# Graph attention on 16 x 1024 nodes: a step of two query tiles of one head in place of one tile of two heads, mixing matmuls of 256 columns, and mixing ahead of scores on TensorE

## The edit

A unit is now one head and all eight query tiles; a step is two query tiles of that head (t and t + 4), with q and k of the head loaded into both halves of the partitions. A mixing matmul has 256 columns (eight tiles of 32) in place of 128; the two column halves of the array take even and odd key blocks, and their two results are added later on GpSimd. There are half as many mixing matmuls, in two chunks, in the first two of a unit's four steps. In a step TensorE takes the mixing chunk first and then the scores; the output projection stays in the fourth step. Of the two row normalisations of a step one moves from GpSimd to ScalarE. The mask is a byte per element, for which q is scaled by 2^-80, and is kept for two graphs; v is loaded per head (half the bytes of a unit), and stored by head.

```diff
-    HALVES = 2
-    T = 4
-    UNITS = HALVES * PAIRS
+    T = QT // 2
+    UNITS = HEADS
...
-    CHUNKS = ((0, 11), (11, 22), (22, FJ))
-    NC = len(CHUNKS)
+    PAIRED = FJ // 2
+    CHUNKS = 2
+    CW = PAIRED // CHUNKS
...
-        v_block = sb("v_block", [P, FJ, P], F32)
-        mask = sb("mask", [P, QT, N], BF16)
+        v_block = sb("v_block", [P, 2, FJ, HD], F32)
+        mask = sb("mask", [P, 2, QT, N], U8)
...
+            def normalise(b, t):      # POOL: only the first tile of the step
+                part = prob[:, t % RING, 0, :]
+                nc.gpsimd.tensor_scalar(part, part, row_inv[:, t % RING, 0:1], 1.0, ALU.mult, ALU.mult
+                                        ).then_inc(normed[0], 1)
+            def add_odd(b, par, g):
+                until(pool, halves_kept, b, 2 * UNITS, 4 * (g + 1))
+                part = att[:, par ^ (g // PAIRS & 1), g % PAIRS, :]
+                nc.gpsimd.tensor_tensor(part, part, att_odd[:, :], ALU.add).then_inc(att_kept, 1)
...
-                for j in range(*CHUNKS[c]):
+                for j in range(c * CW, (c + 1) * CW):
                     for i in range(KB):
                         rows = slice(i * BLK, (i + 1) * BLK)
-                        for head in range(2):
-                            cols = slice(head * HD, (head + 1) * HD)
-                            last = nc.tensor.matmul(mixed[cols, i, 0:T * BLK], v_block[rows, j, cols],
-                                                    prob_t[rows, u % 2, head, j, :, :].rearrange("p t r -> p (t r)"),
-                                                    start=j == 0, stop=j == FJ - 1)
+                        for odd in range(2):
+                            cols = slice(odd * HD, (odd + 1) * HD)
+                            last = nc.tensor.matmul(mixed[cols, i, 0:QT * BLK], v_block[rows, u % 2, 2 * j + odd, :],
+                                                    prob_t[rows, u % 2, 2 * j + odd, :, :, :]
+                                                    .rearrange("p e t r -> p (e t r)"),
+                                                    start=j == 0, stop=j == PAIRED - 1)
...
-            def slot(r, t):           # PE
-                if there(r, t + AHEAD, STEPS):
-                    scores(r, t + AHEAD)
+            def slot(b, par, t):
                 u, c = t // T - 1, t % T
-                if c < NC and there(r, u, UNITS):
+                if c < CHUNKS and there(b, u, UNITS):
                     if c == 0:
-                        for o in outs_of(r, t, 1):
-                            until(pe, clipped, r, QT, o + 1)
-                    mix(r, u, c)
+                        for o in outs_of(b, t, 1):
+                            until(pe, clipped, b, QT, o + 1)
+                    mix(b, u, c)
+                if there(b, t + AHEAD, STEPS):
+                    scores(b, t + AHEAD)
...
+            def normalise(b, t):      # ACT: the second tile of the step
+                until(act, inverted, b, STEPS, t + 1)
+                part = prob[:, t % RING, 1, :]
+                nc.scalar.activation(part, part, ACT.Copy, scale=row_inv[:, t % RING, 1:2]).then_inc(normed[1], 1)
+            def keep_halves(b, par, u):
+                nc.scalar.activation(att_part(par ^ (u // UNITS & 1), u % HEADS), mixed_part(0), ACT.Copy
+                                     ).then_inc(halves_kept, 1)
+                nc.scalar.activation(odd_part(u % HEADS), mixed_part(1), ACT.Copy).then_inc(halves_kept, 1)
```

More of the change, by code:

```diff
@@ L8 @@
 I32 = mybir.dt.int32
+U8 = mybir.dt.uint8
 ALU = mybir.AluOpType
@@ L317, in attend, with outs_of, masks_of, there @@
     Z_RING = 2
-    TAIL = 26
+    TAIL = 44
     def out_slot(o):
[L321 to L328, removed]
+        return o // QT * STEPS + 39 + T * (o % QT)
+    def outs_of(b, t, shift=0):
+        return [o for o in range(-2 * QT if b is not FIRST else 0, QT)
+                if out_slot(o) + shift == t and not (isinstance(b, int) and b * QT + o < 0)]
+    def masks_of(b, t, shift=0):
+        if b is LAST:
+            return []
+        begun = not (isinstance(b, int) and b == LAST - 1)
+        return [n for n in range(QT + begun) if T * n + shift == t]
     def rounds(engine, slot):
         for t in range(-AHEAD, STEPS):
[L332 to L335, removed]
-        for t in range(STEPS + TAIL):
[L337 to L345, removed]
+            slot(FIRST, 0, t)
+        for t in range(STEPS):
+            slot(FIRST + 1, 1, t)
+        with engine.Fori(1, BATCH // 2 - 1) as r:
+            for p in range(2):
+                for t in range(STEPS):
+                    slot(r * 2 + p, p, t)
+        for t in range(STEPS):
+            slot(LAST - 1, 0, t)
+        for t in range(STEPS + TAIL):
+            slot(LAST, 1, t)
+    def there(b, n, per):
+        return not (b is FIRST and n < 0) and not (b is LAST and n >= per)
     with ExitStack() as ctx:
@@ L424, in _, with load_qk @@
         @block.sync
         def _(sp):
-            def load_qk(r, u):
-                b, half, g = r + u // UNITS, u % UNITS // PAIRS, u % PAIRS
-                until(sp, scored, r, STEPS, (u - 1) * T)
+            def load_qk(b, u, e):
+                h = u % HEADS
+                rows, of = slice(e * HD, (e + 1) * HD), slice(h % 2 * HD, (h % 2 + 1) * HD)
+                until(sp, scored, b, STEPS, (u - 1) * T)
                 sp.nop(nofuse=True)
-                sp.dma_start(q_part[:, u % 2, :, :].bitcast(F32),
-                             qk_all[one(b), g, :, QH:QL + 1, half * T * P:(half + 1) * T * P]
+                sp.dma_start(q_part[rows, u % 2, :, :].bitcast(F32),
+                             qk_all[one(b + u // UNITS), h // 2, of, QH:QL + 1, e * T * P:(e + 1) * T * P]
@@ L443, in load_v @@
                 sp.nop(nofuse=True)
[L444 to L455, removed]
+                for i in quarters:
+                    sp.dma_start(v_block[i * BLK:(i + 1) * BLK, u % 2, :, :],
+                                 v_all[one(b + u // UNITS), u % HEADS, :, :, :].rearrange("o c j d -> c (o j) d")
+                                 ).then_inc(v_in[u % 2], 16)
@@ L469, in _ @@
[L469 to L476, removed]
-            def slot(r, t):
[L479 to L492, removed]
+                sp.dma_start(rows_of(out, b + o // QT, o % QT), z[:, o % Z_RING, :]).then_inc(z_free[o % Z_RING], 16)
@@ new lines, in _ @@
+            for e in range(2):
+                load_qk(FIRST, 0, e)
+            for t in range(T):
+                for n in (t, t + T):
+                    sp.dma_start(adj_first[:, n * N:(n + 1) * N], rows_of(adj, FIRST, n)).then_inc(first_in, 16)
+                if t == 0:
+                    sp.dma_start(wo_raw, wo.rearrange("(g p) n -> p g n", p=P)).then_inc(wo_in, 16)
+                    sp.dma_start(bias_raw, bo.rearrange("(a n) -> a n", a=1).to_broadcast([P, D])).then_inc(bias_in, 16)
+                sp.wait_ge(first_in, (t + 1) * 32)
@@ new lines, in _ @@
+            load_v(FIRST, 0, range(KB))
+            for e in range(2):
+                load_qk(FIRST, 1, e)
+            def slot(b, par, t):
+                u, e = (t + 6) // T, (t + 6) % T
+                if e < 2 and there(b, u, UNITS) and not (b is FIRST and u < 2):
+                    load_qk(b, u, e)
+                u, e = (t + 2) // T, (t + 2) % T
+                if e < 2 and there(b, u, UNITS) and not (b is FIRST and u < 1):
+                    load_v(b, u, (2 * e, 2 * e + 1))
+                for n in masks_of(b, t, -2):
+                    load_adj(b, n)
+                for o in outs_of(b, t, -1):
+                    load_x(b, o)
+                for o in outs_of(b, t, 6):
+                    store(b, o)
@@ L556, in _, with slot @@
             pool.wait_ge(consts, 4)
-            def slot(r, t):
-                if there(r, t + 1, STEPS):
-                    for head in range(2):
-                        normalise(r, t + 1, head)
-                for o in outs_of(r, t, -1):
-                    split_low(r, o)
-                for o in outs_of(r, t, 1):
-                    add_x(r, o)
-                for o in outs_of(r, t, 4):
-                    finish(r, o)
-                for n in masks_of(r, t):
-                    make_mask(r, n)
+            def slot(b, par, t):
+                if there(b, t + 1, STEPS):
+                    invert(b, t + 1)
+                    normalise(b, t + 1)
+                g = t // (2 * T) - 1
+                if t % (2 * T) == 2 and there(b, g, PAIRS):
+                    add_odd(b, par, g)
+                for o in outs_of(b, t, -2):
+                    split_low(b, par, o)
+                for o in outs_of(b, t, 1):
+                    add_x(b, o)
+                for o in outs_of(b, t, 4):
+                    finish(b, o)
+                for n in masks_of(b, t):
+                    if n < QT:
+                        make_mask(b, par, n)
             rounds(pool, slot)
@@ L581, in scores @@
```

(72 more changed lines are left out.)

256 lines of the change are left out of this document (119 added, 137 removed).

## The computation

```python
q = (inputs @ Wq + bq).reshape(bs, n, 8, 64)      # k and v likewise
logits = jnp.einsum('bqhd,bkhd->bhqk', q, k) / np.sqrt(64)
logits = jnp.where((adj > 0)[:, None, :, :], logits, -1e9)
attn = jax.nn.softmax(logits, axis=-1)
out = jnp.einsum('bhqk,bkhd->bqhd', attn, v).reshape(bs, n, 512)
x = layernorm(x + relu(out @ Wo + bo))
```

## Where the time went without the edit

| | |
|---|---|
| median of three | 4456.93 us (4442.08 to 4480.02) |
| the profiled execution | 4499.63 us, its span 4497.8 us |
| busy: PE, VectorE, ScalarE, GpSimd | 3711.7, 2843.9, 1680.0, 2299.6 us |
| weight loads (beside the matmuls) | 2880.0 us |
| chain that ended last | PE 56%, issue 17%, VectorE 2% |
| TensorE instructions | 77,952 matmuls, as many weight loads |

### Profiler output for the unedited kernel

The page is one execution under the profiler, slowest core; times in us unless marked ns, Lnnn a source line. Parts: engine busy times, 40 slices in busy tenths (PEclk is TensorE's granted clock), DMA queues, the critical chain, the costliest instruction groups (busy, mean ns, idle before and its releaser), DMA issues.

```text
span 4497.8 us, 182750 instructions
## 1 busy us (share of the span) xinstructions
PE 3711.7 (83%) x77952; PEld 2880.0 (64%) x77952; DVE 2843.9 (63%) x3753; ACT 1680.0 (37%) x2727; POOL 2299.6 (51%) x2560
## 2 busy tenths in 40 slices
PE   8999999998677778877778777787878877777786
PEld 6888888886456656666656555665666665665565
DVE  3333333333777777777767777777777777777773
ACT  2122222221344444444434444444444444444442
POOL 0000000000566767767766766776676766676665
PEclk9999999999799999899988988988998888899998
DMA  6555555555676666766666667676677667676663
GB/s 213 172 194 198 171 196 196 168 196 170 170 193 178 184 188 184 198 186 176 191 181 178 179 190 185 175 191 185 178 196 188 178 189 190 172 199 182 173 189 87
DMA packets 346771, 821.57 MB, mean 183 GB/s; under 512 B 48768, under 2 KB 114304, under 8 KB 329600
## 3 DMA queue, kind: packets, MB, share of 16 engines
q1 hardware_dynamic: 345984, 810.22, 63.6%
HBM read 608.70 MB, written 201.33 MB: 180 GB/s over the span
## 4 chain that ended last, share of the span: by engine, by line
PE 56%; issue 17%; DVE 2%; DMA 0%; POOL 0%; SPq 0%; ACT 0%; DVEq 0%; POOLq 0%
PE mixed L601 25%; PE score L585 20%; PE mixed L615 10%; PE mixed L612 2%; DVE prob L706 1%; DVE prob_t L716 1%; DMA k_part<-qk_all 0%; DMA adj_in<-in_adj_dram 0%; POOL z L538 0%; DVE stats L723 0%; SPq L445 0%; POOL att_lo L530 0%; DVE neg_max L706 0%; ACT z L662 0%; DVEq L33 0%
## 5 line engine op out<-in xcount | busy, mean ns | idle before, releaser
L638 ACT ACTIVATE prob<-prob,neg_max 128x1024 f32<-128x1024 f32 x1024 | 1174.7, 1148 | 1508.6 <-DVE neg_max L706 1508.6
L706 DVE CUSTOM_DVE_ANT_0 prob<-score,mask 128x1024 f32<-128x1024 f32 x1024 | 1211.2, 1220 | 812.7 <-PE score L585 762.7
L601 PE MATMUL mixed<-prob_t,v_block 32*64 32x128 f32 x65536 | 1204.8, 283 | 411.1 <-issue 408.1
L601 PEld LDWEIGHTS mixed<-prob_t,v_block 32*64 32x64 f32 x65536 | 1035.1, 135 | 639.9 <-issue 636.1
L716 DVE STREAM_TRANSPOSE prob_t<-prob 128x1024 f32<-128x1024 f32 x1024 | 1211.8, 1222 | 13.4 <-POOL prob L525 13.2
L525 POOL TENSOR_SCALAR prob<-prob,row_inv 128x1024 f32<-128x1024 f32 x1024 | 1139.5, 1126 | 89.4 <-POOL row_inv L519 89.4
L585 PE MATMUL score<-k_part,q_part 64*128 64x512 f32 x6144 | 953.4, 440 | 259.7 <-issue 210.6
L585 PEld LDWEIGHTS score<-k_part,q_part 64*128 64x128 f32 x6144 | 585.3, 200 | 502.9 <-issue 330.2
L519 POOL TENSOR_TENSOR row_inv<-row_sum,neg_one 128x2 f32<-128x2 f32 x512 | 361.4, 706 | 889.5 <-ACT prob L638 880.4
L500 POOL MEMSET bias_pad<- 128x512 f32 x1 | 0.5, 524 | 1100.2 <-POOLq L52 1100.2
L221 ACT ACTIVATE out_qk<-bank,bias_qk 128x512 fp32r<-128x512 f32 x256 | 176.0, 689 | 809.4 <-PE bank L181 801.0
(11 more groups left out here) (43 smaller groups left out, 2805.2 us busy)
## 6 DMA issues: line engine op xcount, KB each, us to landing
v_block<-v_all SPq DMA_DIRECT2D x1024, 176.0 KB, 4.3
qk_all<-out_qk SPq DMA_DIRECT2D x256, 512.0 KB, 2.8
k_part<-qk_all SPq DMA_DIRECT2D x128, 1024.0 KB, 10.2
v_block<-v_all SPq DMA_DIRECT2D x512, 160.0 KB, 6.5
q_part<-qk_all SPq DMA_DIRECT2D x128, 512.0 KB, 5.8
adj_in<-in_adj_dram SPq DMA_DIRECT2D x128, 512.0 KB, 10.6
x_raw<-in_x_t_dram SPq DMA_DIRECT2D x32, 1024.0 KB, 7.8
v_all<-out_v SPq DMA_DIRECT2D x512, 64.0 KB, 1.6
```

Source lines behind the costliest of these rows:

```text
L601: last = nc.tensor.matmul(mixed[cols, i, 0:T * BLK], v_block[rows, j, cols], prob_t[rows, u % 2, head, j, :, :].rearrange("p t r -> p (t r)"),
L638: nc.scalar.activation(part, part, ACT.Exp, bias=neg_max[:, t % RING, head:head + 1], scale=-1.0, accum_out=row_sum[:, t % RING, head:head ...
L706: nc.vector.tensor_tensor_reduce(out=prob[:, t % RING, head, :], in0=score[head][:, :], in1=mask[:, q_tile(t), :], scale=-SCALE, scalar=3e ...
```

## Expected

The prediction took TensorE to set the pace in attend, 26.2 us a unit. Its sum was 4,457 - 550 + 420 + 25 + some 80, about 4,435 us, range 4,260 to 4,640.

## Measured

The edit cost 3.9% of the run time.

The changed kernel takes 4642.71 us (median of four, 4640.66 to 4642.98) where the kernel before, run beside it, takes 4468.48: a ratio of 1.0388, 95% interval 1.032 to 1.0456. It is slower by 3.9%.

What follows compares the result with a forecast made beforehand.

Steps and rivals of the forecast that it cites:

- Both large terms: In attend: some 550 us off for fewer instructions and wider mixing on TensorE, and 420 us added for its new order.
- the clock: TensorE's new gaps behind VectorE lower its clock for projection and mixing: 2 us a unit, 4,690 us; slower overall given 0.36.
- 3 to 3.5 us given back, 420 us: Per unit in attend: projection, mixing, then scores in one TensorE row between two score tiles make VectorE wait.
- 22 to 23 us without stalls: Length of a unit in attend by TensorE's new order, against 19.5 to 20 before.
- Fewer and wider mixing matmuls: TensorE's mixing: up to 1.2 us a unit off, issue waits 1.5 instead of 4.8; together 4 to 4.5, some 550 us.
- ScalarE's chain, 80 us: ScalarE gains 1.15 us a step, a wait for GpSimd and the copies of two halves: some 80 us added.
- The tail, 25 us: At the kernel's end: the last outputs take some 25 us more.

## Review

### Why the prediction was wrong

The forecast was 4,435 us, some 20 below the kernel before; the changed kernel takes 4642.7, 174 above it and 208 above the forecast. The forecast took 550 us off for fewer and wider mixing matmuls, put 420 back for TensorE's new order and added 25 for the last outputs and 80 for ScalarE. Both large terms had the right sign. The 420 was too small, the clock was put at nothing, and since the terms nearly cancelled, that turned the sign of the sum.

**The main cause: TensorE's order.** In the changed kernel TensorE runs scores, the output projection, a wait for its bank and the first mixing chunk in one stretch, and the next scores come 11.7 us after the last ones, while VectorE needs some 4.7 us for a step. VectorE then stands idle for 5.75 us, has no second score tile to work ahead on, and in the last two steps of the unit TensorE has some 1.7 us of scores each and waits in turn. Putting the scores back ahead of the mixing, and nothing else, the kernel takes 4091.7 us: the order costs 551 us, and without it the change would have been 8.4% faster than before. With the mixing left first and only the projection moved one step earlier it takes 4230.1 us, so three quarters of the loss come with the projection's place. The order does not cost in every kernel: with one head a unit, mixing matmuls of 128 columns and three chunks, mixing first is 62 us faster (4682.3 against 4744.6).

**The step that failed in the sum: "3 to 3.5 us given back, 420 us".** The forecast put a unit at 22 to 23 us without stalls in the new order, against 19.5 to 20 before. Measured, the order costs 551 us, 131 more. With TensorE's waits filled by matmuls of no use, so that the granted clock is 0.98 and 0.99 of 2.4 GHz in the two orders, they still differ by 505 us, so most of the error is not the clock's. A unit takes 24.5 to 24.7 us there with mixing first and some 20.9 with the scores ahead. The long stretch was sized about right: 9.3 us, where the forecast had 3.2 of projection, 3.4 of mixing, 1.6 of scores and about 1 for the bank. The unit was not. Its four stretches take 9.3, 5.2, 4.3 and 5.7 us, and the forecast's own pieces for them, 9.2, 5.0 and twice 4.9, already make 24.0; how it came to 22 to 23 it does not say.

**The other step that failed: the clock, a rival and not a term.** Idle gaps that lower the clock were named as the strongest way to the slower side, at 2 us a unit and 4,690 us, and put at nothing in the sum. The granted clock did fall: behind a stretch in which TensorE is busy 2.3 of 8.4 us, the granted clock is 0.50, which is 1.2 GHz, in the scores and the start of the projection. Filling the gaps gives 166 us back, 1.3 us a unit, and leaves 4477.1 us, 42 above the forecast. The mechanism was right; it belonged in the sum, since the forecast itself had two gaps near 3 us in every unit. Not all of it is new: from 1,300 to 3,900 us the granted clock was 0.90 in the kernel before and is 0.84 in the changed one.

**Fewer and wider mixing matmuls: right, and undersized by themselves.** The forecast took TensorE's waits on the issue of instructions from 4.8 to 1.5 us a unit and up to 1.2 us off the mixing. These waits went from 596 us in 3,200 to 3, and the mixing itself gained only 7%, some 0.6 us a unit. Put back to 128 columns, the changed kernel takes 586 us more, and with the scores ahead 788 more, with the issue waits back at 399 us in 2,600. With three mixing chunks in place of two the wide matmuls gain 279 us with mixing first and 639 with the scores ahead.

**What that gain had to pay for was left out.** Without the order, the forecast amounts to -550 + 25 + 80 = -445 us; measured, with the scores put back ahead, 4091.7 - 4466.6 = -375. Two things that the sum did not have stand in this number. One is the layout of one head a unit: at 128 columns and three chunks, with the scores ahead, it costs 296 us (4744.6 against 4449.1) before the wide matmuls take 639 off. In that layout VectorE waits 231 us in 2,600 for normalised rows, against 12 in 3,200 before; what makes the layout dearer stays open. The other is the clock: with the waits filled this kernel takes 3972.5 us, 119 less. The step from three mixing chunks to two, which the forecast never weighed either, costs nothing here (4105.2 us with three). In the changed kernel it costs 239 us (4403.6 with three), so it belongs to the order's loss: with three chunks the order costs 298 us in place of 551.

**ScalarE's chain, 80 us: wrong for its main part.** With its share of the normalisation back on GpSimd the changed kernel takes 4642.9 us, no different. VectorE waits for scores there, and for normalised rows only 2 us in 3,200. ScalarE's two copies were not tried by themselves in this kernel. With the scores ahead the share of the normalisation gains 185 us (4276.7 without it).

**The tail, 25 us: right.** From the last scores to the end it is 99 us in the changed kernel (4542 to 4641) and 74 before (4424 to 4498).

### What to carry to other kernels

Where two engines hand single-buffered tiles to and fro, compare the longest run of work on one between two hand-overs with the other's work per tile. Here a run of 11.7 us stood against 4.7 us of work, the other engine idled 5.75 us, and the shorter runs later in the unit did not win it back. So try first to put a hand-over between two pieces of side work (here projection and mixing), which gave 413 us back, or to cut the piece in the long run smaller, which gave 239. Cutting it gave nothing once the scores stood ahead. Add the stretches of a whole unit up one by one before naming its length. Where what a forecast takes off and what it puts back are each some twenty times their difference (here 550 and 525 against 25), its sign is not known, and a rival that the forecast itself creates (here the clock in the new gaps) belongs in the sum.

### What the runs showed of the hardware

In the kernel before, with mixing matmuls of 128 columns, some 300 of TensorE's 317 issue waits from 1,200 to 4,400 us come one, two or three times 128 matmuls (with their weight loads 256 instructions) behind the one before. Half of them last 0.3 to 1.7 us, and a quarter 3 to 7 us; this quarter holds more than half of the time. With matmuls of 256 columns, where 128 passes take 3.64 us, they are all but gone in the changed kernel (3.1 us in 3,200) and with the scores put ahead, but not everywhere: with the projection moved one step earlier 120 us in 2,600 are left. That they are the fetching of instructions fits their spacing and the 16.4 kB packets of the instruction queue but was not shown apart.

Extra matmuls that compute nothing made two kernels faster, by 166 and by 119 us: the granted clock went from 0.84 to 0.98 and from 0.89 to 0.99 (1,300 to 3,900 us), and most of them stood in time that TensorE would have waited. In the first, its waits for VectorE from 1,300 to 3,900 us fell from 600 us to 191.
